# A transformer layer with expert feed-forwards: keys and queries stacked on chip instead of through memory, joined key tiles in attention

## The chip, the cores and the metric

The kernel runs on one Trainium2 chip, on all eight of its cores. Four cores share one of the two batch entries, and each owns a quarter of its 2048 rows: 32 of every 128. A time is that of the slowest core, in device microseconds, median over runs.

## The reference

The input x is 2 x 2048 x 256, f32. Three steps follow one another:

```
x = x + 0.5 * ffn(layernorm(x))
x = x + attention(layernorm(x))
x = x + 0.5 * ffn(layernorm(x))

ffn:  gates = softmax(x @ Wr.T + br)            # 8 experts
      mask  = gates > 0.5                        # at most one expert for a row, often none
      out   = sum_e mask_e * (x @ We[e].T + be[e])
attention: cq = gelu(x @ wq + bq); ckv = gelu(x @ wkv + bkv)     # 64 wide
      q = gelu(concat(cq @ wqc + bqc, rope(x @ wqr + bqr)))      # 16 heads of 16
      k = gelu(concat(ckv @ wkc + bkc, rope(x @ wkr + bkr)))
      v = ckv @ wv + bv
      out = softmax(causal(q k.T / 4)) v @ wo + bo
```

## The kernel before, in words

All engine programs are written out by hand with semaphores. Every core works through the following stages.

**Router** (lines 476 to 510, 819 on, 1107 on). The 2048 rows (xs, 16 tiles of 128) are loaded in four blocks of 512. DVE takes their statistics (L1119), POOL the inverse root (L613), DVE normalises (L1112). The normalised rows are stored to a table in memory, xn_d. PE turns them (L828) and computes the logits (L847), ACT copies, PE turns the logits back (L836), and DVE forms gates. POOL clears qs (L623) and sets the ones column of vg in the same stretch.

**Choosing and early experts.** Only a few rows pass the gate of 0.5. DVE ranks them through products of one-hot tables (L1226 to L1252) and gets row numbers idx. If no more than 256 rows are chosen, two tiles of 128 are enough; `more_than_fast` branches to more. POOL gathers the chosen rows from xn_d and from x (L635), PE multiplies with all eight experts (L862; each weight and each row as a high and a low part of type F32R, three products for one), DVE adds up the chosen expert (L1155, L1159), normalises anew (L1200), and POOL scatters the new rows into xn_d and x1_d (L647). Then all rows are loaded again from xn_d into xs (L520).

**Blocks** (L924 to L975). For each of four blocks of 512 rows, PE turns the rows (L927), multiplies for the shared latent (cc, L951), the rotated parts of keys (L958) and of the core's own queries (L961), the plain parts (L966, L967) and the values (L971). ACT applies gelu and splits the result into a high part (L750), POOL computes the low part (L667). SP stores both parts of keys and queries in a table in memory, kq_d (L549), and loads them back into stacks ks and qs (L537, L541). In a stack, 64 of the 128 partitions belong to one head: 16 rows high, 16 high again (or low), 16 low (or high), two rows of ones for the offset, the rest zero. So one F32R product gives a score in three partial products. In qs the other head's 64 partitions are zero, and a product over all 128 rows gives one head. The second half of the heads is stored and loaded after all blocks (`stack_parts(n, 1)`).

**Maxima and attention.** The 16 heads form four groups of four. For each group 40 products of 128 queries by 512 keys (`maxima`, L939) are reduced by DVE to row maxima (L1270; with the causal mask L1273). They are folded, turned, copied to mrow and moved by SP into two rows of qs (L577), as an offset of the scores. Then, for each of 16 key tiles of 128 keys, PE computes the scores of a pair of heads and adds the causal bound (L1010, L1014), ACT takes the exponential (L781), and PE multiplies with the values (L1026), four heads side by side in strips of 32 columns. The order of all this is fixed ahead by `attention_steps`, which keeps a rough clock for each engine and places maxima of later groups between the steps of the current one. By this order 4 maxima stand in the blocks, 48 ahead of the first score, and 45, 46, 17 and 0 within the four groups.

**Tail.** Four tiles of own rows go through the output projection, norm, router and the experts (L1057 to L1103).

Three queues matter around the change: SP's, which issues nearly all transfers in program order; POOL's with gathers, scatters and low parts; and PE's, which is strictly in order.

## Time and profile before

| what | value |
|---|---|
| median of 3 runs | 368.78 us (368.41 to 368.79) |
| profiled execution, slowest core (core 1), span | 362.6 us |
| spans of all cores | 355.3 to 362.6 us |
| median of the runs less this span | 6.2 us |
| PE busy | 271.7 us (75%) |
| DVE busy | 202.9 us (56%) |
| ACT busy | 119.7 us (33%) |
| POOL busy | 45.0 us (12%) |
| data moved | 30.16 MB, 23324 packets |

The span counts from the first to the last instruction of the core. The profiled execution's own time isn't given apart from its span, so the difference of 6.2 us to the median stands for what lies around it. Busy shares are averages over stages with different limits, so the stages are read one by one. A clock share of 1.00 is 2.4 GHz, 0.50 is 1.2 GHz. A PE record of an f32 product is split in two (x4 is two products); an F32R product has one.

### The profile page before, as it was taken

What the parts mean: (1) busy time and instruction counts of PE and PEld (TensorE: products, weight loads), DVE (VectorE), ACT (ScalarE), POOL (GpSimd) and SP (SyncE); (2) the same over time, 40 slices, a digit from 0 to 9 for tenths busy, and PEclk for the clock granted to TensorE, in tenths of its full rate; (3) what the DMA queues carried; (4) which work ended last, traced back from release to release, by engine and by line L of the source; (5) the groups of instructions that cost most, each with busy time, mean ns of one, the idle gap of its engine ahead of it and who ended that gap; (6) DMA issues with size and microseconds to landing.
All of it is one profiled execution on the core that took longest, in us unless ns stands there. A gap on an engine that the chain in (4) does not pass through costs nothing.

```text
span 362.6 us, 4717 instructions; the slowest of 8 cores (355.3 to 362.6 us)
## 1 busy us (share of the span) xinstructions
PE 271.7 (75%) x1659; PEld 161.9 (45%) x1659; DVE 202.9 (56%) x502; ACT 119.7 (33%) x211; POOL 45.0 (12%) x66
## 2 busy tenths in 40 slices
PE   0558159207776395739609999999999999998996
PEld 0322147104444252314305557556655664676564
DVE  2980865500632748739805898788888000235785
ACT  0324300003433223000005554654474667752200
POOL 4470050500131113000000020000000000000000
PEclk9987659855996877555557999999999999999999
DMA  6949059855169688699990000000000000000000
GB/s 165 328 166 184 23 86 115 117 122 177 25 204 179 194 183 177 186 158 149 150 149 3 0 0 4 3 0 4 3 0 2 4 1 2 2 2 0 15 16 29
DMA packets 23324, 30.16 MB, mean 83 GB/s; under 512 B 2950, under 2 KB 14734, under 8 KB 23280
## 3 DMA queue, kind: packets, MB, share of 16 engines
q1 hardware_dynamic: 21760, 26.91, 35.9%
q10 hardware_dynamic: 1152, 2.10, 2.6%
q0 software_dynamic: 384, 0.80, 0.7%
q8 instruction: 15, 0.25, 0.3%
q14 instruction: 13, 0.11, 0.1%
HBM read 19.37 MB, written 9.04 MB: 78 GB/s over the span
## 4 chain that ended last, share of the span: by engine, by line
PE 50%; DMA 25%; DVE 12%; SPq 5%; issue 3%; POOL 2%; ACT 2%; DVEq 0%; POOLq 0%
PE psum L1010 12%; DMA kq_d<-part 11%; PE psum L939 11%; PE psum L1026 10%; PE psum L1094 6%; DMA gx<-x_dram,idx 4%; DMA qs<-mrow 3%; DVE xs L1112 3%; DVE pmax L1270 2%; PE psum L1014 2%; DMA ks<-kq_d 2%; DMA xs<-xn_d 2%; SPq L541 2%; SPq L537 2%; DMA xs<-x_dram 2%
## 5 line engine op out<-in xcount | busy, mean ns | idle before, releaser
L781 ACT ACTIVATE prob<-psum 128x1024 f32<-128x1024 f32 (+15 forms) x128 | 75.7, 624 | 102.9 <-PE psum L1014 102.3
L939 PE MATMUL psum<-ks,qs 128*128 128x512 f32 x160 | 78.5, 559 | 19.4 <-DMA ks<-kq_d 8.5
L1270 DVE TENSOR_REDUCE pmax<-psum 128x1 f32<-128x512 f32 x96 | 61.9, 684 | 30.2 <-PE psum L939 29.7
L1010 PE MATMUL psum<-qs,ks 128*128 128x512 f32 (+15 forms) x256 | 60.9, 330 | 12.1 <-DMA qs<-mrow 11.9
L939 PEld LDWEIGHTS psum<-ks,qs 128*128 128x128 f32 x160 | 33.4, 222 | 51.2 <-issue 27.4
L1010 PEld LDWEIGHTS psum<-qs,ks 128*128 128x128 f32 x256 | 43.9, 193 | 25.7 <-DMA qs<-mrow 12.4
L1273 DVE CUSTOM_DVE_ANT_0 unread_max<-psum,mask_q 128x512 f32<-128x512 f32 x64 | 42.3, 685 | 6.8 <-PE psum L939 6.5
L1026 PE MATMUL psum<-prob,vg 128*17 128x512 f32 (+15 forms) x512 | 41.7, 398 | 0.0
L1014 PE MATMUL psum<-mask_right,mask_left 128*128 128x32 bf16 x256 | 27.8, 184 | 0.0
L1287 DVE SCALAR_TENSOR_TENSOR by_cos<-psum,br_s,cos_s 128x512 f32<-128x512 f32 (+1 forms) x8 | 4.4, 551 | 37.5 <-PE psum L958 17.4
L1094 PE MATMUL psum<-wet_r,ks 128*128 128x512 f32 x96 | 25.2, 407 | 0.0
L927 PE MATMUL psum<-ident,xs 128*128 128x128 f32 x32 | 6.3, 364 | 23.3 <-DMA xs<-xn_d 16.7
L1014 PEld LDWEIGHTS psum<-mask_right,mask_left 128*128 128x128 bf16 x256 | 15.0, 99 | 12.4 <-issue 9.4
L667 POOL TENSOR_TENSOR part<-gel,part 128x640 fp32r<-128x640 f32 x8 | 12.5, 1560 | 57.4 <-ACT part L750 57.4
L1094 PEld LDWEIGHTS psum<-wet_r,ks 128*128 128x128 f32 x96 | 17.3, 189 | 4.5 <-issue 0.9
L828 PE MATMUL psum<-ident,xs 128*128 128x128 f32 x32 | 7.0, 389 | 16.4 <-DVE xs L1112 16.4
L674 POOL TENSOR_TENSOR mhl<-nmax,mhl 128x16 f32<-128x16 f32 x4 | 0.9, 221 | 135.0 <-DVE mhl L1321 135.0
L927 PEld LDWEIGHTS psum<-ident,xs 128*128 128x128 f32 x32 | 5.4, 194 | 26.4 <-issue 26.4
L828 PEld LDWEIGHTS psum<-ident,xs 128*128 128x128 f32 x32 | 5.6, 202 | 17.7 <-issue 12.7
L1112 DVE TENSOR_SCALAR xs<-xs,mean_var,rstd 128x256 f32<-128x256 f32 x16 | 12.5, 847 | 0.3 <-POOL rstd L613 0.3
L862 PE MATMUL psum<-wet_r,xh_a 128*128 128x512 f32 x32 | 12.2, 468 | 0.0
L1026 PEld LDWEIGHTS psum<-prob,vg 128*17 128x17 f32 x512 | 8.5, 95 | 8.0 <-ACT prob L781 4.8
(174 smaller groups left out, 302.4 us busy)
## 6 DMA issues: line engine op xcount, KB each, us to landing
kq_d<-part SPq DMA_DIRECT2D x16, 320.0 KB
ks<-kq_d SPq DMA_DIRECT2D x16, 256.0 KB, 7.3
xs<-x_dram SPq DMA_DIRECT2D x4, 512.0 KB, 7.5
wet_s<-wet_dram SPq DMA_DIRECT2D x4, 512.0 KB, 11.6
xn_d<-xs SPq DMA_DIRECT2D x4, 512.0 KB, 7.6
ks<-one_r SPq DMA_DIRECT2D x2, 1024.0 KB, 18.1
xs<-xn_d SPq DMA_DIRECT2D x4, 512.0 KB, 10.2
ks<-kq_d SPq DMA_DIRECT2D x16, 128.0 KB, 8.2
```

Of the source, the lines that this page charges most:

```text
L667: pool.tensor_tensor(part[:, z, 1, :], gel[:, z, :], part[:, z, 0, :].bitcast(F32), ALU.subtract).then_inc(bs["l"], 1)
L781: act.activation(prob[:, (NT * g + j) % NPB, 2 * p:2 * p + 2, c0:Q], psum[:, 2 * p:2 * p + 2, c0:Q], ACT.Exp, scale=SCALE).then_inc(c_exp, 1)
L828: last = pe.transpose(psum[:, 2 * (n % 2) + k, t * P:(t + 1) * P], xn_of(TPB * n + t)[:, k * P:(k + 1) * P], ident[:, :])
L862: last = pe.matmul(psum[:, q % RING, :], x_of(u, x, k), wet_r[:, w, k, c * BLK:(c + 1) * BLK], start=(n == 0), stop=(n == 3 * KT - 1))
L939: pe.matmul(psum[:, slot.bank, :], qs[:, ga, h % 2, a * P:(a + 1) * P], ks[:, ga, c * BLK:(c + 1) * BLK], start=True, stop=True).then_inc( ...
L1010: pe.matmul(psum[:, 2 * p + x, c0:Q], ks[:, ga, j * P:(j + 1) * P], qs[:, ga, x, c0:Q], start=True, stop=False)
L1014: last = pe.matmul(psum[:, 2 * p + x, c0:c0 + OWN], mask_left[:, :], mask_right[:, :], start=False, stop=True)
L1026: last = pe.matmul(psum[h * VW:h * VW + VC, 6, c0:Q], vg[:, j, g * HG + h, :], prob[:, (NT * g + j) % NPB, h, c0:Q], start=(j == 0), stop= ...
L1094: last = pe.matmul(psum[:, q % RING_OWN, :], (xh_e, xl_e)[x][:, k, a * P:(a + 1) * P], wet_r[:, w, k, c * BLK:(c + 1) * BLK], start=(n == ...
L1112: dve.tensor_scalar(xn_of(v), x_of(v), mean_var[:, v, 0:1], rstd[:, v:v + 1], ALU.subtract, ALU.mult).then_inc(f["xn"], 1)
L1270: dve.reduce_max(best, psum[:, slot.bank, :], AX_X).then_inc(c_read, 1)
L1273: dve.tensor_tensor_reduce(out=unread_max[:, slot.n % 2, :], in0=psum[:, slot.bank, :], in1=mask_q[:, :], scale=1.0, scalar=LOWEST, op0=AL ...
```

## The change

- The tables in memory (xn_d, x1_d, kq_d) go, with all their stores, loads and scatters. The normalised rows stay turned on chip (xnT, all 2048 columns).
- Chosen rows: DVE compares a table of slot numbers with each row's rank (at_slot), PE sums up row and expert numbers, POOL gathers x alone, and the rows are normalised again on chip. What the experts change in a normalised row (change, high and low part) is spread onto xnT by products with a one-hot table at_token (32 products of 512 columns), and onto the own rows x_own by 16 of 256 columns.
- Blocks become five rounds. Round 0 makes all 512 own queries; rounds 1 to 4 make keys and values of a block. A stack comes from a product of a selection table with the high and low parts, four steps of four products a round, each copied by ACT to ks or qs. All 40 maxima of group 0 stand between these steps (`EARLY_A_ROUND` pairs per round).
- qs loses its zero half. Scores, masks and maxima use only 64 partitions: one head the lower, the other the upper half.
- Key tiles j and 16 - j are joined to a unit of 512 columns in the first three groups: 9 units for 16 tiles, one exponential for both. The last group keeps single tiles.
- POOL's tables and clearings wait until all rows are normalised. mask, output weights and own rows are loaded at the start.

By the new order no maximum of group 0 is left behind the rounds, 12 maxima stand ahead of the first score, and 39, 42, 27 and 0 within the four groups.

```diff
+PAIRED = [(0,)] + [(j, NT - j) for j in range(1, NT // 2)] + [(NT // 2,)]
+UNITS = [PAIRED] * (G - 1) + [[(j,) for j in range(NT)]]
...
-SHARED_EARLY = (5, 7)
-Q_STACK = (0, 0, 1)
-K_STACK = (0, 1, 0)
-STACK_ROWS = {Q_STACK: ((0,), (1, 2)), K_STACK: ((0, 1), (2,))}
...
+SHARED_EARLY = (6, 7)
+EARLY_A_ROUND = (0, 3, 6, 6, 5)
...
+def block_steps():
+    order, open_pairs = [("cc", 0), ("rot", 0)], []
+    def pair(left):
+        if left and open_pairs:
+            order.extend(open_pairs.pop(0))
+            return left - 1
+        return left
+    for r in range(ROUNDS):
+        left = EARLY_A_ROUND[r]
+        order.append(("plain", r))
+        if r == 0:
+            order.append(("rope", r))
+        else:
+            order.append(("v", r))
+            left = pair(left)
+        if r + 1 < ROUNDS:
+            order.append(("cc", r + 1))
+            left = pair(left)
+        for z in range(2):
+            for half in range(2):
+                order.append(("sel", r, z, half))
+                if r and z == half == 0:
+                    c = r - 1
+                    open_pairs += [[("max", 0, 2 * p + e, a, c) for e in range(2)] for a in range(c, QT) for p in range(PAIRS)]
+                else:
+                    left = pair(left)
+                if z == half == 0 and r + 1 < ROUNDS:
+                    order.append(("rot", r + 1))
+                    left = pair(left)
+        if r + 1 < ROUNDS:
+            order.append(("rope", r + 1))
+    while open_pairs:
+        order.extend(open_pairs.pop(0))
+    return order
...
-            for n in range(NBLK):
-                for z in range(2):
-
...
-                    for r in range(2):
-                        sp.dma_start(kq_d[z * H // 2:(z + 1) * H // 2, r, :, n * KQ:(n + 1) * KQ],
-                                     part[:, z, r, :].bitcast(F32)).then_inc(bs[f"stored{z}"], 16)
...
+            for r in range(2, ROUNDS):
+                sp.wait_ge(bs["by"], BY * (r - 1))
+                sp.dma_start(trig[:, r % 2, :, :], given["trig"][r]).then_inc(s_trig[r % 2], 16)
...
+            pool.wait_ge(ra["xn"], NT)
+            for dst, pattern, first, by_row in ((number_s[:, :], [[1, SLOTS_A_PASS]], 1, 0), (told[:, :, 0], [[P, NT]], 0, 0),
+                                                (told[:, :, 1], [[0, NT]], 0, 1), (number_t[:, :], [[1, S]], 0, 0)):
...
-            pool.memset(qs[:, :, :, :].bitcast(F32), 0.0).then_inc(s_vpad, 1)
...
-                    for src, table, done in ((xn2, xn_d, "scattered"), (gx, x1_d, "moved")):
-                        dst, at = rows(table, units[u])
-                        pool.indirect_dma_start(out=dst, out_offset=at, in_=src[:, u % 2, :], in_offset=None,
...
+                    if i:
+                        pool.wait_ge(f["share_l"], 2 * i)
+                    pool.indirect_dma_start(out=gx[:, u, :], out_offset=None, in_=given["x"],
+                                            in_offset=bass.IndirectOffsetOnAxis(ap=idx[:, u:u + 1], axis=0)
...
+                    if r:
+                        act.activation(ks[:, pairs, (r - 1) * BLK:r * BLK], psum[:, 4:6, :], ACT.Identity, bias=ones_row[:, :]
...
+                for t in range(NT):
+                    dve.tensor_scalar(at_slot[:, t, :], number_s[:, :], ranks[:, t:t + 1], None, ALU.is_equal).then_inc(f["at_slot"], 1)
...
+                    for n in range(NBLK):
+                        dve.tensor_scalar(at_token[:, u, n * BLK:(n + 1) * BLK], number_t[:, n * BLK:(n + 1) * BLK], token_of[:, u:u + 1],
+                                          None, ALU.is_equal).then_inc(f["at_token"], 1)
...
+                    dve.tensor_tensor(change[:, u, :], xn2[:, u, :], gxn[:, u, :], ALU.subtract).then_inc(f["change"], 1)
...
+                    dve.wait_ge(f["spread"], NBLK * i + n + 1)
+                    rows = xnT[:, :, n * BLK:(n + 1) * BLK]
+                    dve.tensor_tensor(rows, psum[:, 2 * (n % 2):2 * (n % 2) + 2, :], rows, ALU.add).then_inc(f["applied"], 1)
...
+                for n in range(NBLK):
+                    if n >= 2:
+                        pe.wait_ge(f["applied"], NBLK * i + n - 1)
+                    for k in range(KT):
+                        for m, (u, of) in enumerate((u, of) for u in range(2) for of in (change_h, change_l)):
+                            last = pe.matmul(psum[:, 2 * (n % 2) + k, :], of[:, u, k * P:(k + 1) * P], at_token[:, u, n * BLK:(n + 1) * BLK],
+                                             start=(m == 0), stop=(m == 3))
...
+                pe.wait_ge(bs["stacked"], count_stacked(c + 1, g))
...
-                pe.matmul(psum[:, slot.bank, :], qs[:, ga, h % 2, a * P:(a + 1) * P],
-                          ks[:, ga, c * BLK:(c + 1) * BLK], start=True, stop=True).then_inc(c_slot, 1)
...
+                rows = slice(HALF * (h % 2), HALF * (h % 2 + 1))
+                pe.matmul(psum[:, slot.bank, :], qs[rows, ga, a * P:(a + 1) * P],
+                          ks[rows, ga, c * BLK:(c + 1) * BLK], start=True, stop=True).then_inc(c_slot, 1)
...
+                    after(pe, bs["gelp"], r)
+                    to = psum[0:DC, 0, :] if r else own_view(psum[0:DC, 0, :])
+                    for k in range(KT):
+                        last = pe.matmul(to, wcq_s[:, k, kind * DC:(kind + 1) * DC], columns(r, k), start=(k == 0), stop=(k == KT - 1))
...
+                    _, r, z, half = e
+                    pe.wait_ge(bs[f"l{z}"], r + 1)
...
+                    after(pe, bs["stacked"], count_stacked(r, 2 * z + half) - 1)
+                    for b in range(2):
+                        for low in range(2):
+                            last = pe.matmul(psum[:, 4 + b, :], select[:, int(r > 0), low, 2 * half + b, :], part[:, z, low, :],
+                                             start=(low == 0), stop=(low == 1))
+                    last.then_inc(bs["sel_mm"], 1)
...
+                    for j, at, c0, w in pieces(unit):
+                        for x in range(2):
+                            rows = slice(HALF * x, HALF * (x + 1))
+                            pe.matmul(psum[:, 2 * p + x, at:at + w], ks[rows, ga, j * P:(j + 1) * P], qs[rows, ga, c0:Q],
+                                      start=(j == unit[0]), stop=False)
```

PE's order in one full block, that of the third before (cc is L951, L927 turns the next block, L958 and L961 are the rotated parts, L966 and L967 the plain ones, L971 the values, L939 a maximum):

```order
L951 MATMUL psum<-xnT,wcq_s 128x512 x2
L927 MATMUL psum<-ident,xs 128x128 x8
L958 MATMUL psum<-xnT,wr_s 128x512 x2
L961 MATMUL psum<-xnT,wr_s 128x128 x2
L966 MATMUL psum<-ccT,wc_s 128x512
L967 MATMUL psum<-ccT,wc_s 128x128
L971 MATMUL psum<-wv_s,ccT 128x256 x4
L939 MATMUL psum<-ks,qs 128x512 x4
```

And in the round for the second key block in the changed kernel (L930 plain, L935 values, L905 maxima, L918 cc of the next round, L947 selection, L925 rotation):

```order
L930 MATMUL psum<-ccT,wc_s 128x512
L935 MATMUL psum<-wv_s,ccT 128x256 x4
L905 MATMUL psum<-ks,qs 128x512 x2
L918 MATMUL psum<-xnT,wcq_s 64x512 x2
L905 MATMUL psum<-ks,qs 128x512 x2
L947 MATMUL psum<-part,select 128x512 x4
L925 MATMUL psum<-xnT,wr_s 128x512 x2
L905 MATMUL psum<-ks,qs 128x512 x2
L947 MATMUL psum<-part,select 128x512 x4
L905 MATMUL psum<-ks,qs 128x512 x2
L947 MATMUL psum<-part,select 128x512 x4
L905 MATMUL psum<-ks,qs 128x512 x2
```

The turning is gone, the own-query products have a round of their own, and selections of four products with pairs of maxima between them are new.

PE's order in attention before, key tiles 3 and 4 of group 0 (L1010 scores, L1014 mask, L939 a maximum of the next group, L1026 values):

```order
L939 MATMUL psum<-ks,qs 128x512 x2
L1010 MATMUL psum<-qs,ks 128x416 x2
L1014 MATMUL psum<-mask_right,mask_left 128x32 x2
L939 MATMUL psum<-ks,qs 128x512
L1010 MATMUL psum<-qs,ks 128x384 x2
L1014 MATMUL psum<-mask_right,mask_left 128x32 x2
L939 MATMUL psum<-ks,qs 128x512
L1026 MATMUL psum<-prob,vg 17x448 x4
```

And in the changed kernel, the second pair of heads of unit 2 and the start of unit 3, and the values of unit 1 (L987 scores, L997 mask, L905 maxima, L1009 values):

```order
L987 MATMUL psum<-qs,ks 128x448 x2
L987 MATMUL psum<-qs,ks 128x64 x2
L997 MATMUL psum<-mask_right,mask_left 128x2x32 x2
L905 MATMUL psum<-ks,qs 128x512 x2
L987 MATMUL psum<-qs,ks 128x416 x2
L987 MATMUL psum<-qs,ks 128x96 x2
L997 MATMUL psum<-mask_right,mask_left 128x2x32 x2
L905 MATMUL psum<-ks,qs 128x512
L1009 MATMUL psum<-prob,vg 17x480 x4
L1009 MATMUL psum<-prob,vg 17x32 x4
```

A score step has four products where it had two, together 512 columns for each head, and a step of values has two pieces of four products.

## Rows read from the trace of the kernel before

**Rows 1.** The page, chain that ended last, shares of the span by line
```profile
PE psum L1010 12%; DMA kq_d<-part 11%; PE psum L939 11%; PE psum L1026 10%; PE psum L1094 6%; DMA gx<-x_dram,idx 4%; DMA qs<-mrow 3%; DVE xs L1112 3%; DVE pmax L1270 2%; PE psum L1014 2%; DMA ks<-kq_d 2%; DMA xs<-xn_d 2%; SPq L541 2%; SPq L537 2%; DMA xs<-x_dram 2%
```

**Rows 2.** Busy time by stage: length, engines' busy us (instructions), granted clock, DMA share, GB/s
```profile
0.00:35.20 35.20, 18.28 (x64) 8.29 (x64) 18.83 (x49) 8.57 (x11) 15.66 (x30) 0.90 0.76 210
35.20:85.70 50.50, 20.03 (x100) 14.77 (x100) 24.06 (x63) 6.25 (x14) 10.14 (x12) 0.67 0.62 113
85.70:171.00 85.30, 59.81 (x162) 33.05 (x162) 48.13 (x101) 20.51 (x29) 12.48 (x8) 0.72 0.74 157
171.00:190.50 19.50, 7.15 (x16) 3.32 (x15) 8.51 (x26) 0.00 (x0) 0.22 (x1) 0.50 1.03 148
190.50:228.00 37.50, 37.50 (x285) 22.61 (x285) 29.18 (x66) 18.94 (x31) 2.99 (x5) 0.93 0.01 2
228.00:265.00 37.00, 37.00 (x311) 22.29 (x311) 31.19 (x72) 19.51 (x33) 0.22 (x1) 1.00 0.01 2
265.00:295.00 30.00, 30.00 (x283) 17.40 (x284) 13.58 (x32) 18.94 (x33) 0.22 (x1) 1.00 0.01 2
295.00:325.00 30.00, 29.30 (x303) 17.67 (x303) 5.93 (x23) 21.66 (x44) 1.50 (x4) 1.00 0.00 1
325.00:362.60 37.60, 32.61 (x153) 22.48 (x148) 23.51 (x71) 5.28 (x19) 1.55 (x4) 1.00 0.04 15
```

**Rows 3.** Timeline, 16 to 26 us: start, duration, engine, line, operation
```profile
16.09 1.36 DVE L1112 TENSOR_SCALAR xs<-xs,mean_var,rstd 128x256 f32<-128x256 f32 x4
...
17.61 6.92 POOL L623 MEMSET qs<- 128x8192 f32 x1
17.70 8.44 DVE L1112 TENSOR_SCALAR xs<-xs,mean_var,rstd 128x256 f32<-128x256 f32 x4 [0.25 <-POOL rstd L613]
```

**Rows 4.** Timeline, 45 to 70 us, POOL, PE and DVE
```profile
45.32 1.34 POOL L635 DMA_INDIRECT gxn<-xn_d,idx  x1 [20.31 <-DVE idx L1252]
...
48.53 0.66 PE L888 MATMUL psum<-ident,gxn 128*128 128x128 f32 x2 [4.68 <-DMA gxn<-xn_d,idx]
...
50.40 1.20 PE L862 MATMUL psum<-wet_r,xh_a 128*128 128x512 f32 x2
...
62.22 0.62 PE L862 MATMUL psum<-wet_r,xh_a 128*128 128x512 f32 x2
...
62.91 0.62 PE L862 MATMUL psum<-wet_r,xh_a 128*128 128x512 f32 x2
...
65.20 0.69 PE L880 MATMUL psum<-be_s,maskT 8*128 8x256 f32 x2
...
68.98 0.41 DVE L1200 TENSOR_SCALAR xn<-gx,u_mean_var,u_rstd 128x256 f32<-128x256 f32 x1 [0.95 <-POOL u_rstd L613]
```

**Rows 5.** Chain that ended last, in order of time: start, us
```profile
90.64 1.72 PE psum L958 x4
...
178.41 12.03 DMA qs<-mrow
```

**Rows 6.** Groups by line and form: count, busy us, mean ns, idle before
```profile
L1270 DVE TENSOR_REDUCE pmax<-psum 128x1 f32<-128x512 f32 x96 | 61.9, 684 | 30.2 <-PE psum L939 29.7
...
L1273 DVE CUSTOM_DVE_ANT_0 unread_max<-psum,mask_q 128x512 f32<-128x512 f32 x64 | 42.3, 685 | 6.8 <-PE psum L939 6.5
...
L667 POOL TENSOR_TENSOR part<-gel,part 128x640 fp32r<-128x640 f32 x8 | 12.5, 1560 | 57.4 <-ACT part L750 57.4
...
L781 ACT ACTIVATE prob<-psum 128x1024 f32<-128x1024 f32 x8 | 8.1, 1025 | 52.9 <-PE psum L1014 52.9
```

**Rows 7.** Timeline, 265 to 272 us, PE
```profile
265.44 0.71 PE L1010 MATMUL psum<-qs,ks 128*128 128x512 f32 x2
...
266.06 0.72 PE L939 MATMUL psum<-ks,qs 128*128 128x512 f32 x2
...
271.27 1.05 PE L1026 MATMUL psum<-prob,vg 128*17 128x512 f32 x8
```

**Rows 8.** Busy time by stage, 162 to 177 us
```profile
162.00:177.00 15.00, 14.51 (x28) 7.04 (x27) 14.93 (x38) 0.00 (x0) 0.22 (x1) 0.50 1.12 155
```

More of the change, by code:

```diff
@@ L65, in after, with pieces, width @@
         eng.wait_ge(sem, n)
+def pieces(unit):
+    return [(unit[0], OWN * unit[0], OWN * unit[0], Q - OWN * unit[0])] + [(j, 0, OWN * j, Q - OWN * j) for j in unit[1:]]
+def width(unit):
+    return sum(w for _, _, _, w in pieces(unit))
 def max_steps(g, tiles):
@@ new lines, in back @@
+            def back(n):
+                pe.wait_ge(ra["biased"], n + 1)
+                for t in range(TPB):
+                    v = TPB * n + t
+                    last = pe.transpose(psum[:, 6, v * NE:(v + 1) * NE], lgT[:, n % 2, t * P:(t + 1) * P], ident[0:NE, 0:NE])
+                last.then_inc(ra["logit"], 1)
+            turn(0)
+            for n in range(NBLK):
+                if n + 1 < NBLK:
+                    turn(n + 1)
+                pe.wait_ge(ra["xnT"], n + 1)
+                after(pe, ra["biased"], n - 1)
+                for k in range(KT):
+                    last = pe.matmul(psum[0:NE, 4 + n % 2, :], wrt_s[:, k, :], xnT[:, k, n * BLK:(n + 1) * BLK],
+                                     start=(k == 0), stop=(k == KT - 1))
+                last.then_inc(ra["logitT"], 1)
+                if n:
+                    back(n - 1)
@@ L898, in _ @@
+            back(NBLK - 1)
             pe.wait_ge(p_sel, 1)
@@ L915, in _ @@
[L915 to L928 removed]
+            pe.wait_ge(s_later, LATER)
```

1071 lines of the change are left out of this document (503 added, 568 removed).

## The prediction

> **What bounds the kernel now.** I read the chain of waits by line first, then the busy time by stage, then single stretches of the timeline. The chain by line [rows 1] names matmuls (PE) for the attention lines and, beside them, transfers: the store of the key and query parts (kq_d), the fetch of the chosen rows (gx), the stack loads (ks) and the offsets (qs from mrow). The stages [rows 2] say where each bounds. The router takes 35.2 us. From 35.2 to 85.7, choosing, experts, scatter and reload, PE is busy for 20 of 50.5 us. The blocks, 85.7 to 171.0, have a DMA share of 0.74. From 171.0 to 190.5 PE does 7 us of work in 19.5. The four head groups, 190.5 to 325, show PE busy throughout: 37.5, 37.0, 30.0 and 30.0 us. The last 37.6 us are the tail. So transfers rule up to 190 us and PE after it. The span is 362.6 us and the median of the runs 368.78; I carry the 6.2 us between them over unchanged.
>
> **Router.** The last four normalisations of DVE take 8.44 us, the four before them 1.36 [rows 3]. Beside the slow ones POOL clears qs (8192 columns, 6.92 us). The change has no such clearing, and makes POOL's later tables wait for all normalisations. DVE ends at 19.1 instead of 26.1. PE then still has its own queue, so I give back 1 us of the 7: the router ends at 29.1, not 35.2. POOL's tables (2048 numbers, a 2048-column clearing, 12 small copies, by 6.92 us for 8192 columns about 3.5 us for the two large ones, 8 to 9 us in all) start at 19.1 and are ready by 28, while the gates come some 2 us behind 29.1, so they are hidden.
>
> **Choosing to the last spread row.** Before, the gather is issued at 45.3, 10.1 us after the router, and lands at 48.5 [rows 4]. The change replaces a dozen small operations, and two products of 1024 columns, by 16 comparisons of 256 columns; a DVE operation of that width costs 0.34 us in the fast case [rows 3], less in bf16, so 2.1 to 5.4 us and I take 3.5, 1.3 less than what goes. Issue at 37.9, second tile landed at 42.7 (issue plus 3.2 and the 1.6 between two). Only x is fetched now, so statistics, root, normalisation, turn and split stand ahead of the products: 3.9 us, to 46.6. The 48 expert products keep their 14.8 us (50.40 to 65.20 [rows 4]): 61.4. Behind them sums, statistics, root and normalisation took 4.2 us (65.20 to 69.39 [rows 4]); two tiles' change, cast and rest add 2.3: 67.9. New: 32 spreading products of 512 columns. Three such products start 0.69 us after one another at the full clock (62.22 to 62.91), so 0.23 each, and about twice that after an idle stretch (the first pair took 1.20 against 0.62 [rows 4]). The first 8 or 9 slow, the rest fast: 9.4 us. With 16 half-wide products for the own rows (2 us) and the last additions this ends at 80.5. What goes is the scatter and the reload of all rows: first block product at 85.7 before. Gain so far 5.2 us. The removed gxn gather, the two scatters and four stores leave POOL's and SP's queues, and nobody waits for them.
>
> **Blocks.** Before: 85.3 us for four blocks [rows 2], with sixteen stores and all stack loads. Now five rounds (one for queries), and no transfer but the tables, loaded two rounds ahead. A fully multiplied f32 product pair over 512 columns costs 1.72 us [rows 5]. A full round has three of them (cc, rot, v) and half of one (plain): 6.0; 16 selection products at 0.23: 3.7; up to 12 maxima products at about 0.25: 3.0; with changes between them PE has 13.5. A second chain runs beside it: four selections in turn, each 0.92 us of products, a copy of 1024 columns (ACT takes 1.03 us for so many [rows 6]) and the wait between, 8.5 us, since both banks serve every selection; ahead of it stand plain, its activation, cast and POOL's rest (0.9 + 0.7 + 0.6 + 1.56 x 512/640 = 3.4 us), mostly under v and cc. DVE has 12 maxima of about 0.65 (61.9 us for 96 and 42.3 for 64 [rows 6]), 7.8, and 4 for rotation and values. Three strands of 12 to 13.5 us with only two banks between the maxima: I take 15 to 16 for rounds 1 to 3, 16.5 for start and queries, 14 for the last, together 78. Perfect overlap gives 62, no overlap 98. The blocks end at 158.5. Before they ended at 171.0, already with 40 of group 0's maxima or nearly, as now.
>
> **Into attention.** Then comes the offsets' way: fold, four maxima, turn, mrow, transfer. Before, that transfer took 12.03 us [rows 5], behind the late stack loads (DMA share 1.03 [rows 2]). Now the queue is empty. The gather, 3.2 us with its issue [rows 4], is the nearest short transfer; I take 2 to 3, and 5 for what is ahead: 7.5 in place of 19.5. Attention starts at 166.
>
> **Attention.** PE sets the pace. Groups 1 and 2 differ by 7.0 us and, by the program's order, by 46 and 17 maxima: 0.24 us each, and 25.9 without any. The change does three things. Nine units per group in place of 16, in three groups, the columns being the same. 36 mask products in place of 64. And each score and maximum uses 64 rows, two heads in different halves. That disjoint parts of the array work at once, the value products show: four heads side by side, 512 columns in full multiplication, are 1.05 us [rows 7], where [rows 5] has 1.72 for two such products one after the other, so 3.44 for four. So I take the halves as concurrent. A score step falls from 0.62 (two products and masks, 265.44 to 266.06 [rows 7]) to about 0.45 in a joined unit, 18 steps: 8.1; values 8.4; a maximum 0.18 in place of 0.24. PE's groups: 24.6, 25 and 22 us. DVE then is late next: 39, 42 and 27 maxima in the three groups at 0.65, and 2 of folds: 27.4, 29.3 and 19.6, the last within two thirds of its group. ACT has 18 exponentials of 1.03 [rows 6] at least, 18.5, which is cover enough. Coupling both, 29.5, 31, 25.5; the last group keeps 16 units and loses 4 us by the halves, 26. Together 112 in place of 134.5. Bounds: 105, DVE alone, and 123 if the halves take turns. On the change of tile shapes: scores over 128 rows and values over 32-wide columns already alternate, and a score step costs 0.1 us more than its products. The Trainium skill, TensorEngine Tiling (Array Packing), Key Properties, says that a change of tiling mode drains the engine. The trace agrees as far as those 0.1 us go; by that rule each of the 129 score and value steps keeps or enlarges its switch, and the sum would be nearer 123.
>
> **Tail.** Same steps, same 37.6 us.
>
> Sum: 29.1 + 51.4 + 78 + 7.5 + 112 + 37.6 = 315.6, plus 6.2: **322 us**, 47 less than before.
>
> **Rivals.**
> (1) The halves take turns. For it: K = 64 products in different row halves never occur in this trace. Attention is 123, time 333.
> (2) The selection chain is not hidden: one pair of banks, ACT in order, and maxima waiting on two banks. For it: in the blocks before, PE is busy for only 59.8 of 85.3 us [rows 2]. Against: those gaps end on transfers. Blocks 98, time 342, with (1) 353.
> (3) The other side: TensorE's clock stays at its lower level of 1.2 GHz through experts' end and blocks, because PE waits in turn for DVE, ACT and POOL. For it: from 162 to 177, with maxima at DVE's pace, the granted clock was 0.50 and did not rise though PE shows 14.5 busy us of 15 [rows 8]; the pair of expert products took 1.20 instead of 0.62. Against: in attention the clock is 0.93 to 1.00 [rows 2], and a slow PE would be always busy here. Price: PE's 13.5 us a round become 26, 12 more over 4.6 rounds, 57 us: 379, slower than before. It decides against the change only if over four fifths of the blocks run so (47 of 57 us). A part of it lies in my range. The Trainium skill, TensorE: Matmul & The Clock Gate, says that the throttle is released by activity; that would rather speak for the full clock in rounds as dense as these.
> (4) The change doesn't do what it says: if over 256 rows were chosen, further passes would run. The trace before shows 48 expert products, two tiles, and the data are the same; so only the branch remains. Chance nearly none.
>
> **How the numbers follow.** My forecast, with its own bounds 310 to 332, has 0.50; (1) 0.22; (2), alone or with (1), 0.20; (3) 0.04; the rest, mostly stages better than taken, 0.04. The range reaches from the forecast with blocks at 62 (306) up to (2), 346. A measurement of this kernel tells 0.2% from no change, 0.7 us: faster 0.95, same 0.01, slower 0.04.
>
> **What would show it.** The last four normalisations near 1.4 us. First block product near 80, last early maximum near 158, first score near 166. No copy to kq_d, and the offsets' transfer below 4 us. In attention DVE busier than 0.85 and score products of the two heads starting under 0.1 us apart; if they start 0.23 apart it is rival 1. A granted clock near 0.5 from 80 to 158 would be rival 3. Wrong it is altogether if the blocks take over 98 us, or if attention takes over 130.

## The result and the profile after

The changed kernel takes 0.9269 of the time before, 95% interval 0.9227 to 0.9311: with 368.97 us before (median of six runs in the same comparison) that is 342 us, 27 us less. The forecast was 322 us, 47 less, with a range of 306 to 346. The six runs of the changed kernel lie between 341.47 and 350.37 us; in the longer ones some cores of the chip were slowed, the ratio rests on the two others, and below a core is read that was not.

Of the profiled execution, the span and mean granted clock of the slowest core and of the one that is read below; the others lie between 335.5 and 343.9 us:

```profile
core 2: 346.5 us, clock 0.830
...
core 5: 335.7 us, clock 0.874
```

Core 5, busy time by stage, with the columns of [rows 2]. The cuts are the end of the router, the first block product, the end of the last selection, the first score product, the output turns that end groups 0 to 2, and the last score product:

```profile
0.00:28.94 28.94, 15.97 (x64) 7.34 (x64) 11.73 (x48) 8.73 (x12) 13.54 (x41) 1.00 0.89 245
28.94:78.90 49.96, 32.97 (x155) 24.57 (x156) 36.47 (x91) 7.50 (x17) 11.30 (x19) 0.76 0.03 8
78.90:174.50 95.60, 79.19 (x200) 39.39 (x200) 41.32 (x81) 36.19 (x44) 21.35 (x19) 0.78 0.05 17
174.50:185.40 10.90, 9.00 (x21) 3.97 (x20) 9.59 (x30) 2.60 (x3) 0.22 (x1) 0.50 0.01 2
185.40:222.40 37.00, 34.55 (x322) 19.77 (x321) 34.33 (x81) 22.85 (x24) 0.22 (x1) 0.94 0.01 2
222.40:252.22 29.82, 28.27 (x281) 15.49 (x279) 27.74 (x67) 17.74 (x19) 0.22 (x1) 1.00 0.01 2
252.22:274.63 22.41, 20.88 (x246) 11.28 (x244) 11.21 (x27) 16.37 (x19) 0.22 (x1) 1.00 0.01 3
274.63:296.56 21.93, 21.78 (x242) 11.84 (x238) 5.36 (x21) 16.30 (x36) 1.48 (x4) 1.00 0.01 2
296.56:335.50 38.94, 33.09 (x162) 22.78 (x158) 23.98 (x74) 5.70 (x20) 1.55 (x4) 0.97 0.04 14
```

Two rows answer to [rows 1] and [rows 3]. The chain of the changed kernel by engine (from the page, which is that of core 2) has almost no transfer left in it, and on core 5 the last four normalisations take what the others take:

```profile
PE 69%; DVE 15%; issue 8%; ACT 4%; DMA 2%; POOL 1%; SPq 0%; DVEq 0%; ACTq 0%
```

```profile
17.53 1.38 DVE L1137 TENSOR_SCALAR xs<-xs,mean_var,rstd 128x256 f32<-128x256 f32 x4 [0.25 <-POOL rstd L579]
```

Against the sum of the forecast, in us on core 5:

| stage | forecast | measured | difference |
|---|---|---|---|
| router | 29.1 | 28.9 | -0.2 |
| choosing to the last own row | 51.4 | 50.0 | -1.4 |
| **blocks** | **78** | **95.6** | **+17.6** |
| offsets' way | 7.5 | 10.9 | +3.4 |
| attention | 112 | 111.2 | -0.8 |
| tail | 37.6 | 38.9 | +1.3 |
| from this core's span to the time | 6.2 | 6.3 | +0.1 |

The last row agrees by chance. In the six runs the time is only 2.4 to 2.9 us longer than the span of the slowest core; the rest is what the slowest core takes longer than core 5.

So one term is far off, and it is so on every core: the blocks take 95.4 to 95.7 us on four cores, 91.8 on core 4 and 99.7 to 104.2 on cores 2, 3 and 6. The stage row shows how: transfers are gone (DMA share 0.05 where it was 0.74), PE is busy for 79.2 of 95.6 us, and the granted clock is 0.78. The five rounds apart, core 5 (the start, then from each plain product to the next, the last to the end of the last selection; clock in the third column from the end):

```profile
   78.92:82.66 3.74, 3.74 (x8) 1.11 (x8) 0.88 (x2) 0.68 (x1) 2.43 (x4) 1.00 0.02 7
   82.66:96.29 13.63, 9.15 (x28) 4.29 (x27) 4.50 (x6) 6.19 (x8) 5.06 (x4) 1.00 0.22 77
   96.29:114.09 17.80, 15.19 (x42) 7.62 (x41) 7.76 (x17) 7.41 (x9) 3.77 (x3) 0.82 0.09 30
   114.09:137.66 23.57, 21.15 (x47) 10.51 (x47) 10.11 (x17) 7.98 (x10) 3.77 (x3) 0.64 0.00 0
   137.66:157.74 20.08, 17.37 (x48) 8.73 (x46) 11.45 (x23) 7.34 (x10) 3.79 (x3) 0.81 0.00 1
   157.74:174.54 16.80, 12.62 (x36) 7.15 (x33) 6.62 (x16) 6.59 (x8) 2.51 (x2) 0.64 0.00 0
```

The start and the queries are at the full clock and last 17.4 us (taken: 16.5). Rounds 1 to 3 were taken at 15 to 16 and last 17.8, 23.6 and 20.1, and the last round, taken at 14, lasts 16.8. Where does the clock fall first? The timeline of the same core, PE and DVE, with the length and cause of PE's wait in brackets:

```profile
104.24 0.75 DVE L1289 SCALAR_TENSOR_TENSOR by_cos<-psum,br_s,trig 128x512 f32<-128x512 f32 x1 [4.31 <-issue]
104.51 1.20 PE L947 MATMUL psum<-part,select 128*128 128x512 f32 x4
105.03 1.53 DVE L1293 SCALAR_TENSOR_TENSOR by_sin<-psum,br_s,trig 64x512 f32<-64x512 f32 x2
...
106.59 0.69 DVE L1278 CUSTOM_DVE_ANT_0 unread_max<-psum,mask_q 128x512 f32<-128x512 f32 x1
...
107.44 1.37 PE L905 MATMUL psum<-ks,qs 64*128 64x512 f32 x2 [1.73 <-DVE pmax L1278]
...
108.74 2.07 PE L947 MATMUL psum<-part,select 128*128 128x512 f32 x4
```

Four selection products last 1.20 us at 104.5 and 2.07 us at 108.7. Between them lies a wait of 1.73 us: the maxima of the pair at 104.08 stay unread in banks 6 and 7, because DVE has the rotation (three operations, 2.3 us) ahead of them in its queue, and the next pair needs those banks. The granted clock of the same core by short stretches falls there, and the first stretch in which it is above 0.55 again begins at 122.9:

```profile
78.90:107.40 28.50, 22.15 (x62) 9.95 (x62) 9.95 (x18) 13.16 (x17) 10.78 (x11) 1.00 0.11 38
107.40:111.40 4.00, 3.82 (x8) 1.92 (x8) 1.90 (x6) 0.55 (x1) 0.50 (x1) 0.55 0.37 131
...
114.90:118.90 4.00, 4.00 (x10) 2.66 (x9) 0.76 (x2) 2.76 (x5) 2.35 (x2) 0.50 0.00 0
118.90:122.90 4.00, 4.00 (x7) 1.08 (x5) 1.95 (x4) 0.00 (x0) 0.17 (x1) 0.50 0.00 0
122.90:126.90 4.00, 4.00 (x11) 1.94 (x10) 1.29 (x2) 1.80 (x2) 0.00 (x0) 0.75 0.00 0
```

That is the pattern, but the length of a wait alone doesn't decide: on the same core PE waits 1.72 us ahead of the first block product, and 1.71 us at the same place of round 3 (up to 152.81), and the clock stays at 1.00 behind both, in round 3 for 9 us more. That the waits are the cause had to be tried. Two theories stood. **Clock:** the work and the chain fit into 78 us, and the rest comes from the lower clock. **Chain** (the forecast's rival 2, which had priced the blocks at 98 and the whole at 342, almost exactly what came out): selection, copy and DVE set the rounds, and the low clock only goes with it.

### The profile page after: what moved, and what is told of

It reads as the page before. It is cut to its first block, busy times and chain, and to the rows that moved or that the text cites. A ratio compares the mean times of both kernels' runs of the same rounds, so it can differ in the third digit from the quotient of the medians.

```text
span 346.5 us, 4714 instructions; the slowest of 8 cores (335.5 to 346.5 us)
## 1 busy us (share of the span) xinstructions
PE 289.3 (83%) x1673; PEld 163.0 (47%) x1673; DVE 201.7 (58%) x518; ACT 133.8 (39%) x191; POOL 50.1 (14%) x90
## 2 busy tenths in 40 slices
DMA packets 7611, 9.95 MB, mean 29 GB/s; under 512 B 1336, under 2 KB 5696, under 8 KB 7584
## 4 chain that ended last, share of the span: by engine, by line
PE 69%; DVE 15%; issue 8%; ACT 4%; DMA 2%; POOL 1%; SPq 0%; DVEq 0%; ACTq 0%
PE psum L905 12%; PE psum L1009 9%; PE psum L947 8%; PE psum L1077 6%; PE psum L987 5%; PE psum L864 4%; PE psum L935 4%; PE psum L874 3%; PE psum L918 3%; PE psum L823 3%; DVE pmax L1275 2%; PE psum L930 2%; ACT ks L744 2%; DMA xs<-x_dram 2%; DVE by_sin L1293 2%
## 5 line engine op out<-in xcount | busy, mean ns | idle before, releaser
L905 PE MATMUL psum<-ks,qs 64*128 64x512 f32 x160 | 70.1, 584 | 11.4 <-DVE pmax L1275 5.1
L1275 DVE TENSOR_REDUCE pmax<-psum 128x1 f32<-128x512 f32 x96 | 61.5, 684 | 23.6 <-PE psum L905 23.3
L905 PEld LDWEIGHTS psum<-ks,qs 64*128 64x128 f32 x160 | 28.3, 222 | 42.6 <-issue 31.2
L987 PE MATMUL psum<-qs,ks 64*128 64x192 f32 (+15 forms) x256 | 42.5, 341 | 0.9 <-ACT prob L757 0.8
L947 PE MATMUL psum<-part,select 128*128 128x512 f32 x80 | 34.0, 563 | 7.9 <-ACT ks L744 4.2
L1009 PE MATMUL psum<-prob,vg 128*17 128x512 f32 (+15 forms) x512 | 38.4, 403 | 0.0
L744 ACT ACTIVATE ks<-psum,ones_row 128x1024 fp32r<-128x1024 f32 x16 | 17.8, 1113 | 39.0 <-PE psum L947 39.0
L987 PEld LDWEIGHTS psum<-qs,ks 64*128 64x128 f32 x256 | 27.4, 197 | 11.4 <-ACT prob L757 6.7
L947 PEld LDWEIGHTS psum<-part,select 128*128 128x128 f32 x80 | 19.2, 265 | 20.4 <-issue 15.2
L997 PE MATMUL psum<-mask_right,mask_left 64*128 64x32 bf16 (+1 forms) x172 | 22.3, 197 | 0.0
L1009 PEld LDWEIGHTS psum<-prob,vg 128*17 128x17 f32 x512 | 10.6, 96 | 14.4 <-issue 12.4
L918 PE MATMUL psum<-xnT,wcq_s 128*64 128x512 f32 x20 | 14.2, 849 | 2.3 <-issue 1.5
L935 PE MATMUL psum<-wv_s,ccT 64*128 64x256 f32 x32 | 14.5, 631 | 0.0
## 6 DMA issues: line engine op xcount, KB each, us to landing
wet_s<-wet_dram SPq DMA_DIRECT2D x4, 512.0 KB, 12.6
```

What stands on the lines that cost most here:

```text
L744: act.activation(ks[:, pairs, (r - 1) * BLK:r * BLK], psum[:, 4:6, :], ACT.Identity, bias=ones_row[:, :]).then_inc(bs["stacked"], 1)
L905: pe.matmul(psum[:, slot.bank, :], qs[rows, ga, a * P:(a + 1) * P], ks[rows, ga, c * BLK:(c + 1) * BLK], start=True, stop=True).then_inc(c ...
L918: last = pe.matmul(to, wcq_s[:, k, kind * DC:(kind + 1) * DC], columns(r, k), start=(k == 0), stop=(k == KT - 1))
L935: last = pe.matmul(psum[:, 2 + t // 2, (t % 2) * E:(t % 2 + 1) * E], ccT[:, t * P:(t + 1) * P], wv_s[:, :], start=True, stop=True)
L947: last = pe.matmul(psum[:, 4 + b, :], select[:, int(r > 0), low, 2 * half + b, :], part[:, z, low, :], start=(low == 0), stop=(low == 1))
L987: pe.matmul(psum[:, 2 * p + x, at:at + w], ks[rows, ga, j * P:(j + 1) * P], qs[rows, ga, c0:Q], start=(j == unit[0]), stop=False)
```

## The experiments

### Work added to the blocks, and one step moved

Three kernels, beside the changed one run again. a_fill1 adds an unused product, on TensorE alone, ahead of each selection and of each pair of early maxima that doesn't stand right behind the values, plain or cc products (a_fill2 adds two, range(2)):

```diff
+            def fill(r):
+                after(pe, bs["v"], 2 * r)
+                for _ in range(1):
+                    pe.matmul(psum[:, 3, :], wet_r[:, 0, 0, 0:P], wet_r[:, 0, 0, 0:BLK], start=True, stop=True)
...
+                if e[0] == "sel":
+                    in_round = e[1]
+                    fill(in_round)
+                elif e[0] == "max" and e[2] % 2 == 0 and not fresh:
+                    fill(in_round)
```

In a_order, in the table of block steps:

```diff
                 order.append(("sel", r, z, half))
+                if z == half == 0 and r + 1 < ROUNDS:
+                    left = pair(left)
+                    order.append(("rot", r + 1))
                 if r and z == half == 0:
...
                 else:
                     left = pair(left)
-                if z == half == 0 and r + 1 < ROUNDS:
-                    order.append(("rot", r + 1))
-                    left = pair(left)
```

> The changed kernel once more, as the measure for the others of this group: 342 us on undisturbed cores, blocks (first block product to last selection product) 96 us, granted clock below 1.0 for most of rounds 1 to 4.

> One unused 128x512 product more on TensorE ahead of each selection and of each pair of early maxima. Clock theory (the blocks take 96 instead of 78 us because TensorE's granted clock falls to 0.64 to 0.83 while it waits for the chain of activation, cast, rest and copy): with fewer gaps the clock stays nearer 1.0 and the blocks shrink to 82 to 90 us although some 30 products of 0.23 us are added; whole kernel 328 to 338. Chain rival (the selection chain and DVE set the round, the clock is only an effect of it): blocks stay at 96 or grow to 100, 342 to 347.

> Two unused products in place of one. Clock theory: granted clock nearer to 1.0 still, blocks 80 to 92, but 14 us of added work at the full clock begin to cost. Chain rival: blocks 100 to 108, kernel 346 to 354.

> The rotation products of the next round one pair of maxima later, so that DVE reads the maxima's banks before it works on the rotation. If the 1.7 us waits of TensorE for DVE at that place are what lets the clock fall, the blocks take 88 to 93 and the kernel 335 to 339. If the gap only moves, no change within 1 us.

| kernel | ratio to before, 95% | blocks, core 5 | clock of rounds 1 to 4 |
|---|---|---|---|
| a_same | 0.9454, 0.9365 to 0.9544 | 91.8 us | 0.83, 0.81, 0.81, 0.50 |
| a_fill1 | 0.8968, 0.8891 to 0.9044 | 81.0 us | 1.00, 1.00, 1.00, 1.00 |
| a_fill2 | 0.8965, 0.8894 to 0.9036 | 83.0 us | 1.00, 1.00, 1.00, 1.00 |
| a_order | 0.8895, 0.8820 to 0.8970 | 78.5 us | 1.00, 1.00, 1.00, 0.64 |

The same kernel came out at 0.9269 in its first comparison and at 0.9454 here, so kernels are compared within a group. All three edits lie below both.

Core 5 of a_same is one of its two best cores. Over all eight cores the blocks take 91.8 us on two and 95.5 to 95.6 on six in a_same; 81.0 to 81.1 on six in a_fill1 (83.0 and 87.5 on the others); 83.0 on six in a_fill2 (84.6 and 84.7); 78.5 to 78.6 on six in a_order (84.7 and 84.9). The fillers came out where the clock theory had them. The gain of a_order was foreseen too small, with blocks of 88 to 93 us: the moved step was worth more than its own waits.

More work for the same engine, in the same order and behind the same chain, makes the blocks of core 5 11 us shorter, and those of most cores 14: the chain theory falls. The second filler costs 2 us where the first gave 11, as an added product does once the clock is up. The rounds of a_same, then those of a_order, core 5:

```profile
   97.40:115.17 17.77, 15.18 (x42) 7.60 (x41) 7.76 (x17) 7.39 (x9) 3.77 (x3) 0.83 0.09 30
   115.17:135.30 20.13, 17.42 (x47) 8.86 (x47) 10.11 (x17) 7.71 (x10) 3.76 (x3) 0.81 0.00 0
   135.30:154.01 18.71, 16.42 (x48) 8.58 (x46) 11.45 (x23) 7.74 (x10) 3.77 (x3) 0.81 0.00 1
   154.01:171.78 17.77, 15.33 (x36) 8.61 (x33) 6.62 (x16) 6.41 (x8) 2.53 (x2) 0.50 0.00 0
```

```profile
   97.53:111.47 13.94, 12.52 (x42) 6.62 (x41) 6.38 (x15) 7.63 (x10) 3.78 (x3) 1.00 0.12 39
   111.47:126.68 15.21, 13.94 (x49) 7.27 (x47) 11.40 (x19) 7.50 (x10) 3.78 (x3) 1.00 0.00 0
   126.68:141.89 15.21, 13.94 (x48) 7.28 (x46) 11.45 (x23) 7.49 (x10) 3.79 (x3) 1.00 0.00 1
   141.89:158.68 16.79, 12.63 (x36) 7.15 (x33) 6.62 (x16) 6.57 (x8) 2.51 (x2) 0.64 0.00 0
```

The two kernels run the same products. Over the six stretches PE is busy for 77.3 us in a_same and for 66.0 in a_order, 11.3 us less, and idle for 14.5 and 12.6. So of the 13.2 us that the order gives back, 1.9 are waits that went and 11.3 are products that ran faster. The waits ahead of the maxima cost little by themselves, and several times as much through the clock. The forecast's length for a full round, 15 to 16 us with PE at 13.5, is what a_order shows at the full clock (13.9, 15.2, 15.2; PE 12.5, 13.9, 13.9). Its blocks take 78.5 us where 78 was forecast, but part of that agreement is luck: the full rounds are 3 us shorter than the sum needs, the last one, still at 0.64, is 2.8 longer, and the start and the queries are 0.9 longer.

The reordering is not clean on every core. On core 0 of a_order the start of the blocks is at 0.68 and round 1 at 0.75 and 18.1 us long; rounds 2 and 3 are again 15.2. Core 2 does the same. These two cores, with spans of 326.6 us against 319.5 to 322.6 for the others, set the time of the kernel. PE waits about 2 us ahead of the first block product on them and on core 5 alike, so why the clock falls there on these alone is open.

### The last round: a_best and a_best2

In the last round nothing fills the gaps between selection and copy. a_best is a_order with unused products there:

```diff
                 elif e[0] == "sel":
                     _, r, z, half = e
+                    if r == ROUNDS - 1:
+                        pe.wait_ge(bs["v"], 2 * r)
+                        for _ in range(3 if z == half == 0 else 2):
+                            pe.matmul(psum[:, 3, :], wet_r[:, 0, 0, 0:P], wet_r[:, 0, 0, 0:BLK], start=True, stop=True)
```

> The changed kernel with the rotation products one pair of maxima later (as in the run named a_order) and, in the last round alone, two or three unused 128x512 products ahead of each selection. Clock theory: rounds 1 to 3 as in a_order at 1.0, the last round at 1.0 as well and 13 instead of 16.8 us long: blocks 75, kernel 4 us below a_order, 323 to 327. Rival (the last round's length is the chain of rest, product, copy alone): 16.5 us or longer, kernel as a_order or slower.

Measured: 0.8847, 0.8665 to 0.9029, lowest time 321.12 us. Round 4, core 4 (core 5 of a_order above had 16.79 us at 0.64):

```profile
140.01:153.31 13.30, 11.30 (x45) 6.46 (x42) 6.61 (x16) 6.57 (x8) 2.52 (x2) 1.00 0.00 1
```

The blocks take 75.2 us, as expected. What the trace shows, 3.5 us less in that round, is too little for the times to confirm: the intervals of a_order and a_best overlap, and on core 3, the slowest, the blocks are 81.2. a_best2 adds one filler more ahead of each pair of maxima up to the first score product.

> The run a_best with one unused product more ahead of each pair of maxima from the last block to the first score product, where TensorE goes at DVE's pace and the granted clock is 0.6 to 0.7. If the clock sets something there, first score product 1 to 2 us earlier and kernel 319 to 325; if DVE alone does, no change against a_best (321 to 327).

Measured: 0.8884, 0.8810 to 0.8959, no gain over a_best. From the last selection to the first score product, core 4, DVE is busy for 9.56 of 10.18 us in a_best; with the fillers that stretch takes 11.63 us. DVE sets the pace there, and added products only lengthen it.

### Attention: which part of the change is worth what

Four kernels. b_halves is the kernel before with each score and maximum over 64 rows; b_half64 is b_halves with the mask products over 64 rows too; a_mask128 is the changed kernel with mask products over 128 rows; a_single has no joined key tiles.

```diff
b_halves
+                        rows = slice(HALF * x, HALF * (x + 1))
-                        pe.matmul(psum[:, 2 * p + x, c0:Q], ks[:, ga, j * P:(j + 1) * P], qs[:, ga, x, c0:Q],
+                        pe.matmul(psum[:, 2 * p + x, c0:Q], ks[rows, ga, j * P:(j + 1) * P], qs[rows, ga, x, c0:Q],
b_half64, in addition (and both mask tables stand in both halves)
-                        last = pe.matmul(psum[:, 2 * p + x, c0:c0 + OWN], mask_left[:, :], mask_right[:, :],
+                        last = pe.matmul(psum[:, 2 * p + x, c0:c0 + OWN], mask_left[rows, :], mask_right[rows, :],
a_mask128 (and the lower half of both tables is zero)
-                        last = pe.matmul(part_of, mask_left[rows, :], bound, start=False, stop=True)
+                        last = pe.matmul(part_of, mask_left[:, :], bound, start=False, stop=True)
a_single
-UNITS = [PAIRED] * (G - 1) + [[(j,) for j in range(NT)]]
+UNITS = [[(j,) for j in range(NT)]] * G
```

> The kernel before, with each score and maximum product over the 64 rows of its own head only (even heads lower half, odd heads upper half), as in the change; units, masks and order stay. Forecast's theory (the halves work at once): a score step falls from 0.62 to about 0.45 us, 64 pairs of steps give 8 to 11 us, attention (first to last score product) from 133.5 to 122 to 126, kernel 357 to 361. Rival 1 (the halves take turns): attention stays at 132 to 135, kernel 367 to 370.

> The run b_halves with its mask products over the 64 rows of each head too (the mask tables stand in both halves). Theory from b_halves (there a 128-row mask product between 64-row products costs about 0.15 us ahead of the next product where 0.06 was usual, and keeps the two heads from overlapping): attention falls from b_halves' 142.7 to 116 to 124 us, below the 133.5 of the kernel before, and the kernel to 350 to 360. Rival (64-row products by themselves slow the kernel before, by the lower granted clock seen in its attention): attention 135 or more, kernel 375 or more.

> The changed kernel with its mask products over 128 rows (lower half of the tables zero, as in the kernel before). If the change of height is what costs: 86 score steps by 0.1 to 0.2 us, attention from 111 to 120 to 130 us. If not: 111 to 113.

> The changed kernel with single key tiles in all groups, 64 units in place of 43. Theory: what joined tiles saved is the step's own part (0.1 us and a mask product each) on 84 score and value steps: attention 4 to 8 us longer (116 to 120), blocks as before. Rival (ACT's and DVE's pace hides it): within 1.5 us.

First to last score product, us, each on one core (before core 1, b_halves and b_half64 core 2, a_mask128 and a_single core 0, changed core 5); the groups are cut at the output turns:

| kernel | heads' products, masks, units | group 0 | 1 | 2 | 3 | sum |
|---|---|---|---|---|---|---|
| before | 128, 128, single | 45.4 | 37.0 | 27.7 | 23.5 | 133.5 |
| b_halves | 64, 128, single | 50.3 | 36.8 | 30.3 | 25.4 | 142.7 |
| b_half64 | 64, 64, single | 38.7 | 30.7 | 25.1 | 21.9 | 116.4 |
| a_single | 64, 64, single | 39.5 | 31.5 | 24.2 | 22.5 | 117.7 |
| a_mask128 | 64, 128, joined | 41.3 | 31.1 | 24.0 | 24.7 | 121.2 |
| changed | 64, 64, joined | 37.0 | 29.8 | 22.4 | 21.9 | 111.2 |

Whole kernels: b_halves has a median of 405.53 us and a_single of 352.19 where before had 369.79, and a_mask128 of 353.86 where before had 368.96; no interval can be given for these three, so the argument rests on their stages.

b_halves went against both theories: neither 8 to 11 us gained nor nothing, but 9 us lost in attention on this core, and 10 to 33 on the others. Two things are mixed in it. In group 1, where the clock is 0.99, it takes 36.8 us, as before does at 1.00 (37.0), while b_half64 takes 30.7 at 1.00: there the 128-row masks eat what the halves bring, and no more. The 9 us lost lie in groups 0, 2 and 3, where the clock is lower (0.77, 0.86, 0.96) than before's (0.94, 1.00, 1.00).

Why the halves bring nothing at the full clock, its timeline and that of b_half64 tell (both at the full clock, TensorE; L1016 and L1017 are the mask products, L1012 scores, L940 maxima, L1028 and L1029 values). b_halves:

```profile
258.48 0.50 PE L940 MATMUL psum<-ks,qs 64*128 64x512 f32 x1
258.48 0.57 PE L1012 MATMUL psum<-qs,ks 64*128 64x160 f32 x2
258.98 0.21 PE L1016 MATMUL psum<-mask_right,mask_left 128*128 128x32 bf16 x2
259.13 0.50 PE L940 MATMUL psum<-ks,qs 64*128 64x512 f32 x1
259.13 0.55 PE L1012 MATMUL psum<-qs,ks 64*128 64x128 f32 x2
259.61 0.21 PE L1016 MATMUL psum<-mask_right,mask_left 128*128 128x32 bf16 x2
259.76 0.52 PE L1028 MATMUL psum<-prob,vg 128*17 128x192 f32 x8
```

b_half64:

```profile
247.62 0.50 PE L940 MATMUL psum<-ks,qs 64*128 64x512 f32 x1
247.62 0.29 PE L1012 MATMUL psum<-qs,ks 64*128 64x64 f32 x1
247.75 0.19 PE L1017 MATMUL psum<-mask_right,mask_left 64*128 64x32 bf16 x1
247.80 0.26 PE L1012 MATMUL psum<-qs,ks 64*128 64x32 f32 x1
247.91 0.19 PE L1017 MATMUL psum<-mask_right,mask_left 64*128 64x32 bf16 x1
247.96 0.19 PE L1012 MATMUL psum<-qs,ks 64*128 64x64 f32 x1
```

The kernel before, where scores, masks and maxima all have 128 rows, core 1:

```profile
266.00 0.22 PE L1014 MATMUL psum<-mask_right,mask_left 128*128 128x32 bf16 x2
266.06 0.72 PE L939 MATMUL psum<-ks,qs 128*128 128x512 f32 x2
```

From the first of two mask products of 128 rows to the 64-row product behind them it is 0.15 us (258.98 to 259.13); where that product has 128 rows too, it is 0.06 (266.00 to 266.06); and behind a mask of 64 rows between 64-row products 0.05 (247.75 to 247.80, 247.91 to 247.96). So it isn't the masks' own height that costs, but the change. The change costs ahead of the masks as well: in b_half64 a maximum of 512 columns, a score and a mask start within 0.13 us, where one after the other the maximum alone would hold the array for about 0.2, so products on different halves run side by side. In b_halves the maximum and the first score also start together at 258.48, but the mask only at 258.98.

The Trainium skill, TensorEngine Tiling (Array Packing), Key Properties, says that a change of tiling mode drains the engine. The traces agree for the height: 0.15 against 0.06 us for a pair of masks and the product behind it. In attention at the full clock it is 6.1 us between b_halves and b_half64 in group 1 alone, and 5.7 between a_mask128 and the changed kernel in groups 1 to 3 together (31.1, 24.0 and 24.7 against 29.8, 22.4 and 21.9). The 26 us and 10 us between the sums hold clock besides.

b_half64: 0.9553, 0.9492 to 0.9614. Its attention is 17.1 us shorter than before, with nothing changed but the height of products. The joined tiles bring 6.5 more (a_single to changed; 4 to 8 expected; 5.3 if both are read on core 0). The sign that the forecast named for the halves is there too: two score products of 416 columns of the changed kernel, core 5, stand in one row of 0.46 us, with starts under 0.01 us apart:

```profile
276.89 0.46 PE L987 MATMUL psum<-qs,ks 64*128 64x416 f32 x2
```

a_mask128 came out at the lower end of its bounds.

### Two waits of the kernel before: b_memset and b_late

```diff
b_memset
+            pool.wait_ge(ra["xn"], NT)
             pool.memset(qs[:, :, :, :].bitcast(F32), 0.0)
b_late, on the DMA queue of SP
-            for n in range(NBLK):
-                stack_parts(n, 1)
...
                                      mrow[m0:m0 + 2 * PAIRS, :].bitcast(F32)).then_inc(c_mst[g], 16)
+                    if g == 0:
+                        for n in range(NBLK):
+                            stack_parts(n, 1)
```

In b_late the loads of wo, bo and x_own follow there as well.

> The kernel before with the clearing of qs on POOL held until DVE's sixteen normalisations are done. Forecast's theory: the last four normalisations take about 1.4 instead of 8.4 us, the router ends 6 us earlier, kernel 361 to 364. Rival: POOL's clearing then delays its tables or the later transfers and gives the 6 us back, 367 to 370.

> The kernel before, with the second half of the stack loads and the loads for the tail issued after the first offsets' transfer. Theory: the 12.03 us of that transfer are its place in the queue, not its own cost: it takes 3 to 4 us, attention starts 8 to 10 us earlier, kernel 358 to 361. Rival: the transfer of 16 rows is slow by itself, 367 to 370.

b_memset: 0.9887, 0.9848 to 0.9927, 4 us (5 to 8 expected). On core 0 the router ends at 28.35 us where before had 33.74 on the same core, and the last four normalisations, here of core 3, take

```profile
17.34 1.38 DVE L1113 TENSOR_SCALAR xs<-xs,mean_var,rstd 128x256 f32<-128x256 f32 x4 [0.25 <-POOL rstd L613]
```

in place of 8.44 [rows 3]. Of the 5.4 us, 4.4 are left at the first block product (85.73 to 81.31). b_late: 0.9867, 0.9756 to 0.9979, so 5 us, between 1 and 9, with 8 to 10 expected. In its trace PE no longer waits for the offsets' transfer; from the offsets' turn to the first score product it is 169.4 to 174.7 on core 2, 5.3 us, where before had 174.5 to 187.9 on the same core and 173.0 to 190.5 on core 1. The mechanism holds: the 12.03 us of [rows 5] were a place in the queue.

The traces also show what takes half of it back. Over the eight cores the first score product comes 9.4 us earlier in the mean (3.4 to 13.6), as expected, but attention then takes 5.0 us longer (0.9 to 10.9). All of that is in group 0, where the first maxima of a later group wait for the stack loads that were moved behind the transfer, 1.3 to 8.6 us by core. Core 5, PE's only wait from 178.94 to 234.3 (us in total, times, longest):

```profile
PE psum L940 <- DMA ks<-kq_d: 8.6, 1, 8.6
```

The changed kernel has no such loads.

## Why the prediction came out as it did

- **Router: as worked out.** 28.9 us against 29.1. b_memset shows the cause alone, with 5.4 us at the end of the router where the forecast gave it 6.1.
- **Choosing, experts, spreading: near, with two misses against each other.** First expert product at 45.4 us (46.6), last 58.9 (61.4), spreading from 65.3 (67.9), own rows done 77.2 (80.5), first block product 78.9. Its parts came 1.2 to 3.3 us earlier than taken, and the 1.7 us between the own rows and the first block product had not been counted; that the stage is within 1.4 us is partly luck.
- **Blocks: the step that failed.** "PE has 13.5" a round, and 15 to 16 for the round, was right in work and in overlap (a_order: 13.9 and 15.2), but every duration in it was a full-clock duration, although the forecast's own rows showed 0.72 for this stage before. The clock's cost stood only in rival 3, priced as all or nothing, at 57 us and 0.04, with the remark that a part of it lay in the range; the sum of 78 had nothing for it. It came in part: the blocks are 17.6 us over. At the 0.72 of [rows 2], the nearest row, 13.5 us a round are 18.8, over 4.6 rounds 24 us more: 102 us for the blocks and 346 in all. The measured 95.6 us, at 0.78, lie between that and 78.
- **Rival 2 had the number (342) and not the cause.** With fillers behind the same chain the blocks are 81, with one step moved 78.5, of which PE is idle for 12.6. At the full clock the chain costs about what the forecast took for it, between its 62 for perfect overlap and its 98 for none. That the 342 us lie in the stated range is owed to this rival's price, not to the mechanism.
- **Offsets' way: too low by 3.4 us.** The transfer is hidden, as said. But between the turn at 180.4 and the first score at 185.4 PE runs eight maxima, 4.84 us for 8 (0.6 each) at clock 0.50, which stand behind the turn and which the forecast had not counted.
- **Attention: the sum right by luck, its parts not.** 111.2 against 112. Group 0 is 37.0 (29.5 taken; DVE is busy for 34.3 of it), group 1 29.8 (31), groups 2 and 3 22.4 and 21.9 (25.5 and 26). DVE was said to be above 0.85 busy in attention: it is 0.93 in groups 0 and 1 and 0.50 and 0.24 after. Halves at work together were the right choice against rival 1, with 17.1 us from them and 6.5 from joined tiles. But it holds only because the change also cut the masks to 64 rows, to which the forecast gave no term: with 128-row masks attention is 121.2, near the 123 of that rival.
- **Transfers:** 9.95 MB in place of 30.16. They have 2% of the chain, where [rows 1] named them beside the attention lines.

The kernel best supported by the runs is a_order (0.8895, upper end 0.8970): its interval lies below both of the changed kernel (0.9227 to 0.9311 and 0.9365 to 0.9544). Its ratio makes 328 us of 369, still 6 above the forecast though its blocks are as forecast; the offsets' way and the two cores with the low clock are most of that. a_best is the same with 3.5 us less in the trace and 321.12 us as its lowest time.

## What to carry to other kernels

Where a stage turns from waiting for transfers to waiting for other engines, cost its products at the granted clock that the stage had before, and put the full clock into the bounds; then look for the waits of TensorE behind which the clock falls, and move the work that the releasing engine has queued ahead of it. A test that costs only a few lines is to add unused products: if the stage gets shorter, the clock has a part in its length. And where products are cut to half the rows, cut every small product between them (masks, biases) to the same rows, or the change of height eats the gain.

## What was not expected of the hardware

- The clock outlasts its cause. In the changed kernel the wait is 1.73 us long, and the granted clock is at 0.50, 1.2 GHz, up to 122.9 us, although from 114.9 on PE shows 4.00 busy us of 4.00. The Trainium skill, TensorE: Matmul & The Clock Gate, Part 1: The HAM clock gate, says that activity releases the throttle; the clock came back in the end, but not at once.
- In b_halves the clock fell in attention, with PE shown as busy throughout: on core 2 0.77 in group 0 (50.26 of 50.26 us busy) and 0.86 in group 2, where before has 0.94 and 1.00. On core 1, span 398.1 us, it stayed at the lower level for 40 us:

```profile
290.00:310.00 20.00, 20.00 (x116) 7.11 (x115) 2.63 (x10) 8.30 (x13) 0.22 (x1) 0.50 0.01 2
310.00:330.00 20.00, 19.99 (x146) 9.21 (x144) 0.68 (x2) 10.56 (x19) 0.00 (x0) 0.50 0.00 1
```

  With masks of 64 rows (b_half64) it is 0.88 and 0.93, in the changed kernel 0.94 and 1.00. A busy share by the profile, whose ends of products are modelled, does not promise the full clock. Whether the draining at each change of height is what lets it fall was not tried apart.
